# Moving the out-projection, the residual, the mean and the squares of three of four row chunks into the last two elements of each cross attention

## The chip, the cores and the metric

The kernel runs on one core of a Trainium2 chip. The metric is device time in microseconds (us) of one execution; the median of several runs is compared. Engines are named as in the profile: PE is TensorE (its weight loads stand apart as PEld), DVE is VectorE, ACT is ScalarE, POOL is GpSimd, SP is the engine that issues the transfers.

## The reference, cut to what matters

The reference is a decoder of two layers on x (32 batch elements, 56 rows, width 128) with a context of 1500 keys for each element. Every sublayer is pre-norm with a residual:

```python
x = x + self_attn0(layernorm(x))        # linear attention
x = x + cross_attn0(layernorm(x), ctx)  # 16 heads, softmax over 1500 keys, out @ Wo.T + bo
x = x + experts(layernorm(x))           # 8 experts, the best 2 weighted
x = x + retention(layernorm(x))
x = x + cross_attn1(layernorm(x), ctx)
x = x + feed_forward(layernorm(x))      # gelu, width 512
# layernorm(x) = (x - mean(x)) / sqrt(var(x) + 1e-5), over the 128 features
```

What matters here is the seam behind each of the two cross attentions: out-projection, residual, then mean, variance and scale of the next layernorm.

## The kernel before, in words

x lies transposed, 128 features on the partitions and all 1792 rows on the free axis, and is worked on in four chunks of 448 rows (`CHUNKS`, `CW`), which are 8 batch elements each. Each engine has its own program; the order on an engine is the order written, and semaphores tie the engines together.

A cross attention walks over the 32 batch elements with `element_loop`. One call `element(it, h)` with number `local` does the scores of element `local`, the softmax and the products with the values of element `local - 1`, and the end of element `local - 2`. So there are two calls more than elements: in call 32 (`B`) only the softmax of element 31 and the end of element 30 are left, in call 33 only the end of element 31. The calls -1 to 1 and 30 to 33 are written out apart from the loop, so `peeled(local, B)` marks code that exists in call 32 alone.

In call 32, PE and ACT take turns. `turned_score(u)` (12 matmuls, L512) fills three PSUM banks, ACT's `exponent(u)` (L855) empties them, and only then can `turned_score(u + 1)` run. Between the turns PE has `turn_max` (L519), `spread_sums` (L534) and `weigh_values` (L527). Behind `exponent(7)` come `weigh_values(1, 0)` and `weigh_values(1, 1)`. In call 33 ACT's `copy_outs` (L868) takes the sums, `spread_sums` spreads the denominators, and DVE's `finish` (L1116 to L1120) divides and writes cT, counted in `fin_done`.

Only then does the seam begin. PE waits for all 32 `fin_done`, runs the out-projection (L709, L710: two fp32 matmuls of 448 columns for each chunk, on PSUM banks 0, 1, 2 and 4), DVE adds bias and residual (`add_projection`, L1031, counted in `x_updated`), and `norm(k)` follows:

```python
for c in range(CHUNKS):                    # PE: mean of a chunk, by a matmul with 1/128 (L407)
    ready(c); mm(bank(c)[:, :CW], w["ones_mean"][:], x[:, cs(c)], ...)
                                           # DVE: cen = x - mean (L1021); ACT: sq = cen * cen (L825)
pe.wait_ge(S["table_ready"], (k + 4) // 3) # POOL has written the variance weights into `outs`
for c in range(CHUNKS):                    # PE: variance, 8 matmuls of 224 columns into one bank (L413)
    pe.wait_ge(S["sq_ready"], CHUNKS * k + c + 1); ...
```

Then ACT takes the square root of all variances at once (L827), DVE the reciprocal (L1023), PE widens it (L424) and DVE scales (L1026). ACT's `norm` begins with a 1x1 square root (`early`, L822), so that the table of the square root is loaded ahead of need. An fp32 matmul stands in the trace as two weight loads and two matmul records, so "x4" under L709 or L710 is two matmuls.

Of the kernel before, what the change touches and what calls it, by code (L numbers as in the profile page):

```python
# [25 lines left out]
CHUNKS = 4  # L26
# [34 lines left out]
DOUBLES = (slice(0, 2), slice(2, 4))  # L61
NEAR_PAIRS = 3
VROWS = UW // GROUPS
SPREAD = VROWS * GROUPS
# [21 lines left out]
def build(nc, d):  # L86

    ctx = ExitStack()
    with ctx:
# [309 lines left out]
        def _(pe):  # L399
            mm = nc.tensor.matmul  # L400

            def norm(k, ready, meanwhile=None):


                for c in range(CHUNKS):
                    ready(c)
                    mm(bank(c)[:, :CW], w["ones_mean"][:], x[:, cs(c)], start=True, stop=True).then_inc(S["mean_ready"], 1)  # L407
                pe.wait_ge(S["table_ready"], (k + 4) // 3)
                for c in range(CHUNKS):
                    pe.wait_ge(S["sq_ready"], CHUNKS * k + c + 1)  # L410
                    for g in range(2 * c, 2 * c + 2):
                        first = SPREAD - VROWS * (g + 1)
                        r = mm(bank(4)[0:UW, :GW], group_mean[:, first:first + UW], sq[:, g * GW:(g + 1) * GW],  # L413
                               start=(g == 0), stop=(g == GROUPS - 1))
# [81 lines left out]
            def cross(layer, k):  # L496
# [35 lines left out]
                def spread_sums(at):  # L532
# [3 lines left out]
                    r.then_inc(S["den_ready"], 1)  # L536

                def project_k(j, cp, at):
                    project_keys(layer, j, cp, ring[:, at, :])
# [33 lines left out]
                def element(it, h):  # L573
# [10 lines left out]
                    if live(local, -1):  # L584
                        pe.wait_ge(S["exp_done1"], b)
                        turned_score(2, 1 - h)
                    if live(local, 0, 1):
                        pe.wait_ge(S["max_done00"], b + 1)
                        if peeled(local, 1):
                            pe.wait_ge(S[f"ctx_in{h}"], ctx_loads(layer, it, h, 0))  # L590
                        project_v(0, h, 2)
# [11 lines left out]
                    if live(local, -1):  # L603
                        pe.wait_ge(S["exp_done2"], b)
                        turned_score(3, 1 - h)
                    if live(local, 0):
                        pe.wait_ge(S["max_done02"], b + 1)
# [12 lines left out]
                    if live(local, -1):  # L620
                        pe.wait_ge(S["exp_done3"], b)
                        turned_score(4, 1 - h)
                    if live(local, 0, 1):
                        pe.wait_ge(S["max_done11"], b + 1)
# [36 lines left out]
                    if live(local, -1):  # L661
                        pe.wait_ge(S["exp_done6"], b)
                        turned_score(7, 1 - h)
                    if live(local, 0):
                        pe.wait_ge(S["max_done10"], b + 1)
# [41 lines left out]
                pe.wait_ge(S["fin_done"], B * (layer + 1))  # L707
                for c in range(CHUNKS):
                    mm(bank(c)[:, :CW], wt["wo"][:, 0, :], cT[:, 0, cs(c)], start=True, stop=False)  # L709
                    mm(bank(c)[:, :CW], wt["wo"][:, 1, :], cT[:, 1, cs(c)], start=False, stop=True).then_inc(S["proj_ready"], 1)  # L710

# [96 lines left out]
            cross(0, 1)  # L808
            norm(2, x_after(X_A0))
            experts(2)  # L810
# [3 lines left out]
            cross(1, 4)  # L814
            norm(5, x_after(X_A1))
            feed_forward(5)
# [3 lines left out]
        def _(act):  # L820
            def norm(k):
                nc.scalar.activation(early[:], w["eps"][0:1, :], ACT.Sqrt)  # L822
                for c in range(CHUNKS):
                    act.wait_ge(S["cen_ready"], CHUNKS * k + c + 1)
                    nc.scalar.activation(sq[:, cs(c)], cen[:, cs(c)], ACT.Square).then_inc(S["sq_ready"], 1)  # L825
                act.wait_ge(S["var_ready"], k + 1)
                nc.scalar.activation(rstd, bank(4)[0:UW, :GW], ACT.Sqrt, bias=w["eps"][0:UW, :]).then_inc(S["std_ready"], 1)  # L827
# [24 lines left out]

            def cross(layer):
                def exponent(u):
# [42 lines left out]
                def element(it, h):  # L897
                    local = 2 * it + h
                    b = B * layer + local
                    if live(local, -2):  # L900
                        act.wait_ge(S["sums_done11"], b - 1)
# [90 lines left out]
            first_keys(0)  # L992
            cross(0)
            norm(2)
            weights(act, "w_moe")
# [4 lines left out]
            first_keys(1)  # L1000
            cross(1)
            norm(5)
            weights(act, "w_ffn")
# [4 lines left out]
        def _(dve):  # L1008
# [8 lines left out]

            def norm(k):
                for c in range(CHUNKS):
                    dve.wait_ge(S["mean_ready"], CHUNKS * k + c + 1)  # L1020
                    V.tensor_tensor(cen[:, cs(c)], x[:, cs(c)], bank(c)[:, :CW], ALU.subtract).then_inc(S["cen_ready"], 1)  # L1021
                dve.wait_ge(S["std_ready"], k + 1)
                V.reciprocal(rstd, rstd).then_inc(S["rstd_ready"], 1)  # L1023
# [3 lines left out]

            def add_projection(p, bias):
                for c in range(CHUNKS):
                    dve.wait_ge(S["proj_ready"], CHUNKS * p + c + 1)  # L1030
# [39 lines left out]

            def cross(layer, p):
                weights(dve, f"w_cross{layer}")
# [49 lines left out]
                def element(it, h):  # L1122
# [9 lines left out]
                    if live(local, 0):  # L1132
# [4 lines left out]
                        dve.wait_ge(S["s_ready11"], b + 1)  # L1137
                        maxima(1, 1, h, DOUBLES[0])
                    if live(local, -2):
                        dve.wait_ge(S["den_ready"], b - 1)  # L1140
                        finish(b - 2, local - 2, 3)
                    if live(local, 0):
                        dve.wait_ge(S["s_ready12"], b + 1)
# [118 lines left out]
            norm(1)  # L1262
            cross(0, 1)
            norm(2)
            experts()
            norm(3)
            retention()
            norm(4)
            cross(1, 2)
            norm(5)  # L1270
            feed_forward()
# [207 lines left out]
```

## Time and profile before

| what | value |
|---|---|
| median of 3 runs | 1846.46 us (1843.46 to 1851.38) |
| the profiled execution, its own time | 1844.4 us |
| its span, from first to last instruction | 1842.5 us |
| busy: PE, DVE, ACT, POOL | 1707.9, 1294.8, 1197.5, 871.8 us |
| mean granted clock of PE | 0.969 of full |
| start of the out-projection, layer 0 and layer 1 | 836.97 and 1795.53 us |
| start of the square root behind it | 851.02 and 1809.58 us |

The span is what the trace covers; the execution's own time is 1.9 us longer. The two seams are the stretches from 836.97 to 851.02 us and from 1795.53 to 1809.58 us. A granted clock of 1.00 is 2.4 GHz and one of 0.50 is 1.2 GHz.

### The profile page before, as it was taken

How to read it: one execution, taken by the hardware profiler on the slowest of the kernel's cores; microseconds unless marked ns; L12 is line 12 of the kernel's file. 1: busy time of each engine (PE TensorE's matmuls, PEld its weight loads, DVE VectorE, ACT ScalarE, POOL GpSimd, SP SyncE). 2: the span in 40 equal slices, each digit the busy share in tenths (PEclk: the TensorE clock that was granted, in tenths of full speed). 3: DMA queues.
4: the chain of work that ended last, by engine and by line, in shares of the span. 5: the costliest groups of instructions: out<-in, count | busy, mean ns of one | idle time of the engine just before them, and what ended most of it. 6: DMA issues, size and time to landing. Idle time of an engine off the chain costs nothing.

```text
span 1842.5 us, 60129 instructions
## 1 busy us (share of the span) xinstructions
PE 1707.9 (93%) x25568; PEld 1205.1 (65%) x25568; DVE 1294.8 (70%) x2281; ACT 1197.5 (65%) x1782; POOL 871.8 (47%) x369
## 2 busy tenths in 40 slices
PE   7878999999999999986899869999999999999978
PEld 5746777777777777764344636777777777777764
DVE  5677777878787787863233377778787787877852
ACT  2137777777777777771333237777777777777763
POOL 3155555566666555620000255666666555666600
PEclk9889999999999999997899979999999999999999
DMA  3055555555555555530000065555555555555510
GB/s 93 1 137 131 147 145 139 133 133 145 149 143 140 145 144 133 134 98 1 0 0 33 1 162 136 135 133 146 148 144 142 145 143 133 133 138 150 129 48 20
DMA packets 80361, 207.88 MB, mean 113 GB/s; under 512 B 17577, under 2 KB 20657, under 8 KB 80049
## 3 DMA queue, kind: packets, MB, share of 16 engines
q1 hardware_dynamic: 80304, 207.07, 44.5%
q8 instruction: 43, 0.70, 0.2%
q14 instruction: 14, 0.11, 0.0%
HBM read 54.51 MB, written 0.92 MB: 30 GB/s over the span
## 4 chain that ended last, share of the span: by engine, by line
PE 43%; POOL 38%; ACT 11%; DVE 3%; issue 3%; POOLq 0%; DMA 0%; ACTq 0%; DVEq 0%; SPq 0%; PEldq 0%
POOL kT L1307 10%; POOL kroom L1315 10%; PE sums L527 9%; POOL kroom L1311 9%; POOL kroom L1303 9%; ACT kT L842 6%; PE turned L512 6%; PE ring L506 4%; PE ring L486 4%; PE ring L480 4%; PE sums L731 3%; ACT qstack L861 2%; PE turned L743 2%; ACT pT L855 1%; DVE bankmax L1098 1%
## 5 line engine op out<-in xcount | busy, mean ns | idle before, releaser
L1098 DVE TENSOR_REDUCE bankmax<-ring 128x2 f32<-128x1000 f32 x768 | 893.8, 1196 | 247.2 <-PE ring L506 247.2
L855 ACT ACTIVATE pT<-turned 128x1344 f32<-128x1344 f32 x512 | 660.7, 1290 | 187.8 <-PE turned L512 179.3
L1303 POOL TENSOR_TENSOR kroom<-kT,w_zero 128x1500 bf16<-128x1500 f32 x64 | 171.9, 2686 | 527.8 <-ACT kT L842 527.8
L512 PEld LDWEIGHTS turned<-qstack,kstack 128*128 128x128 bf16 x6144 | 332.2, 98 | 125.8 <-issue 75.4
L512 PE MATMUL turned<-qstack,kstack 128*128 128x112 bf16 x6144 | 390.8, 214 | 18.7 <-ACT pT L855 17.9
L527 PE MATMUL sums<-pT,v 128*32 128x112 f32 x12288 | 347.1, 261 | 12.1 <-ACT qstack L861 5.6
L527 PEld LDWEIGHTS sums<-pT,v 128*32 128x32 f32 x12288 | 285.7, 110 | 88.8 <-issue 57.1
L506 PE MATMUL ring<-kstack,qstack 64*64 64x500 bf16 x3072 | 288.2, 398 | 46.0 <-DVE bankmax L1098 29.1
L861 ACT CAST qstack<-sums 2x224 bf16<-2x224 f32 (+1 forms) x512 | 171.3, 334 | 82.8 <-PE sums L519 79.7
L486 PE MATMUL ring<-w_c_wv,ctx_room 128*128 128x128 f32 x1488 | 212.1, 286 | 0.0
L1315 POOL TENSOR_TENSOR kroom<-kT,kroom 128x1500 bf16<-128x1500 f32 x64 | 194.4, 3037 | 9.2 <-POOL kroom L1311 0.5
L1307 POOL TENSOR_TENSOR kT<-kT,kroom 128x1500 f32<-128x1500 f32 x64 | 194.3, 3036 | 5.0
L480 PE MATMUL ring<-ctx_room,w_c_wk 128*128 128x500 f32 x372 | 190.1, 620 | 1.8 <-DVE pT L1080 1.1
L486 PEld LDWEIGHTS ring<-w_c_wv,ctx_room 128*128 128x128 f32 x1488 | 182.2, 193 | 13.8 <-issue 13.8
L1311 POOL TENSOR_TENSOR kroom<-kT,w_zero 128x1500 bf16<-128x1500 f32 x64 | 172.0, 2688 | 9.2 <-POOL kT L1307 0.5
L506 PEld LDWEIGHTS ring<-kstack,qstack 64*64 64x64 bf16 x3072 | 86.6, 104 | 135.5 <-issue 90.0
L842 ACT ACTIVATE kT<-ring,w_c_bk 128x500 f32<-128x500 f32 x186 | 119.6, 675 | 30.7 <-POOL kroom L1315 17.4
L1296 POOL TENSOR_TENSOR qstack<-qall,w_mask 128x896 bf16<-128x896 f32 (+1 forms) x64 | 107.5, 1680 | 13.5 <-ACT qall L895 13.5
L878 ACT COPY v<-ring 128x512 f32<-128x512 f32 x186 | 101.6, 546 | 10.1 <-PE ring L486 2.1
L1367 POOL COPY pT<-cT 128x224 f32 x8 | 3.0, 373 | 201.2 <-PEq L761 186.4
L1217 DVE TENSOR_TENSOR pT<-pT,ring 128x448 f32<-128x448 f32 x64 | 36.9, 618 | 81.8 <-PE ring L746 81.8
L480 PEld LDWEIGHTS ring<-ctx_room,w_c_wk 128*128 128x128 f32 x372 | 61.9, 193 | 45.4 <-issue 36.9
(214 smaller groups left out, 1423.3 us busy)
## 6 DMA issues: line engine op xcount, KB each, us to landing
kstack<-kroom SPq DMA_DIRECT2D x768, 187.5 KB, 3.7
ctx_room<-ctxT_dram SPq DMA_DIRECT2D x64, 750.0 KB, 5.5
qall<-cT SPq DMA_DIRECT2D x12, 336.0 KB, 6.3
kroom<-m_w_dram SPq DMA_DIRECT2D x1, 1024.0 KB
ctx_room<-m_w_dram SPq DMA_DIRECT2D x1, 1024.0 KB
x<-xT_dram SPq DMA_DIRECT2D x2, 448.0 KB, 4.2
outT_dram<-x SPq DMA_DIRECT2D x4, 224.0 KB, 1.9
kroom<-f_w_dram SPq DMA_DIRECT2D x2, 256.0 KB, 3.5
```

What stands on the lines that cost most here:

```text
L480: mm(to[:, :KCW], w[f"c{layer}_wk"][:], ctx_t[cp][:, j * KCW:(j + 1) * KCW], start=True, stop=True).then_inc(S[f"k_ready{j}"], 1)
L486: r = mm(to[0:KW, t * D:(t + 1) * D], ctx_t[cp][:, at:at + KW], w[f"c{layer}_wv"][:], start=True, stop=True)
L506: r = mm(ring[at:at + HR, banks.start + u, :KCW], qroom[h][rows, columns:columns + HR], kstack[rows, h, of_pair, j * KCW:(j + 1) * KCW], s ...
L512: r = mm(turned_scores[0:KW, kt // TPC, kt % TPC * UW:(kt % TPC + 1) * UW], kstack[:, h, u, AT[kt]:AT[kt] + KW], qstack[h][:, u, :, :], st ...
L527: m = mm(pv_sums[VW * c:VW * (c + 1), r, :], v[hp][:, kt, u, :], pT[:, u, kt, :], start=(kt == 0), stop=(kt == KT - 1))
L842: nc.scalar.activation(kT[:, j * KCW:(j + 1) * KCW], at[:, :KCW], ACT.Identity, bias=w[f"c{layer}_bk"][:]).then_inc(S[f"k_done{j}"], 1)
L855: nc.scalar.activation(pT[:, u].rearrange("p t q -> p (t q)").rearrange("p (j c) -> p j c", j=KC), turned_scores[0:KW, :, :TPC * UW], ACT. ...
L1098: V.tensor_reduce(bankmax[:, at:at + 2, j], ring[:, banks, :KCW], AX.X, ALU.max).then_inc(S[f"max_done{i}{j}"], 1)
L1303: G.tensor_tensor(kpart[0], kT[:], zero(KEYS), ALU.add).then_inc(S["k_part0"], 1)
L1307: G.tensor_tensor(kT[:], kT[:], kpart[0], ALU.subtract).then_inc(S["k_rest"], 1)
L1311: G.tensor_tensor(kpart[1], kT[:], zero(KEYS), ALU.add).then_inc(S["k_part1"], 1)
L1315: G.tensor_tensor(kpart[2], kT[:], kpart[1], ALU.subtract).then_inc(S["k_part2"], 1)
```

## The change

For chunks 0, 1 and 2 (`EARLY = 3`; batch elements 0 to 23, which are long finished), the work ahead of the variance is moved into calls 32 and 33. On PE the out-projection of chunk 0 comes behind `turned_score(2)` of call 32, that of chunk 1 behind `turned_score(3)`, that of chunk 2 behind `turned_score(4)`, and the three means behind `turned_score(7)`, ahead of `weigh_values(1, 0)`. DVE adds chunk 0 ahead of `finish` of element 30 and chunks 1 and 2 behind it, and centers the three chunks in call 33 ahead of the last `finish`. ACT does the 1x1 square root (and so the table load) and the three squares at the beginning of call 33, ahead of `copy_outs`. Behind the last `fin_done` the out-projection, the residual, the mean and the square of chunk 3 are left, and the variance of all four chunks. No transfer and nothing on POOL or SP changes; nothing in the loop over the elements changes.

```diff
+EARLY = 3
# PE
+            def mean(c):
+                mm(bank(c)[:, :CW], w["ones_mean"][:], x[:, cs(c)], start=True, stop=True).then_inc(S["mean_ready"], 1)
+
+            def norm(k, ready, meanwhile=None, meant=0):
-                for c in range(CHUNKS):
+                for c in range(meant, CHUNKS):
                     ready(c)
-                    mm(bank(c)[:, :CW], w["ones_mean"][:], x[:, cs(c)], start=True, stop=True).then_inc(S["mean_ready"], 1)
+                    mean(c)
...
+                def project_out(c):
+                    mm(bank(c)[:, :CW], wt["wo"][:, 0, :], cT[:, 0, cs(c)], start=True, stop=False)
+                    mm(bank(c)[:, :CW], wt["wo"][:, 1, :], cT[:, 1, cs(c)], start=False, stop=True).then_inc(S["proj_ready"], 1)
+
+                def early_mean(c):
+                    pe.wait_ge(S["x_updated"], (X_A1 if layer else X_A0) + c + 1)
+                    mean(c)
...
                         turned_score(2, 1 - h)
+                    if peeled(local, B):
+                        pe.wait_ge(S["max_done30"], b)
+                        project_out(0)
...
                         turned_score(3, 1 - h)
+                    if peeled(local, B):
+                        pe.wait_ge(S["max_done32"], b)
+                        project_out(1)
...
                         turned_score(4, 1 - h)
+                    if peeled(local, B):
+                        project_out(2)
...
                         turned_score(7, 1 - h)
+                    if peeled(local, B):
+                        for c in range(EARLY):
+                            early_mean(c)
...
                 pe.wait_ge(S["fin_done"], B * (layer + 1))
-                for c in range(CHUNKS):
-                    mm(bank(c)[:, :CW], wt["wo"][:, 0, :], cT[:, 0, cs(c)], start=True, stop=False)
-                    mm(bank(c)[:, :CW], wt["wo"][:, 1, :], cT[:, 1, cs(c)], start=False, stop=True).then_inc(S["proj_ready"], 1)
+                project_out(EARLY)
...
# ACT
+            def squares(k, chunks):
+                for c in chunks:
                     act.wait_ge(S["cen_ready"], CHUNKS * k + c + 1)
                     nc.scalar.activation(sq[:, cs(c)], cen[:, cs(c)], ACT.Square).then_inc(S["sq_ready"], 1)
+
+            def norm(k, squared=0):
+                if not squared:
+                    nc.scalar.activation(early[:], w["eps"][0:1, :], ACT.Sqrt)
+                squares(k, range(squared, CHUNKS))
...
                 def element(it, h):
                     local = 2 * it + h
                     b = B * layer + local
+                    if peeled(local, B + 1):
+                        nc.scalar.activation(early[:], w["eps"][0:1, :], ACT.Sqrt)
+                        squares(k, range(EARLY))
                     if live(local, -2):
                         act.wait_ge(S["sums_done11"], b - 1)
...
# DVE
+                    if peeled(local, B):
+                        add_early(0)
+                    if peeled(local, B + 1):
+                        center(k, range(EARLY))
                     if live(local, -2):
                         dve.wait_ge(S["den_ready"], b - 1)
                         finish(b - 2, local - 2, 3)
+                    if peeled(local, B):
+                        add_early(1)
+                        add_early(2)
...
+                def add_early(c):
+                    dve.wait_ge(S["bias_out"], layer + 1)
+                    add_projection(p, bias_out, range(c, c + 1))
+
                 element_loop(dve, element)
-                dve.wait_ge(S["bias_out"], layer + 1)
-                add_projection(p, bias_out)
+                add_projection(p, bias_out, range(EARLY, CHUNKS))
```

The calls become `norm(2, ..., meant=EARLY)`, `norm(5, ..., meant=EARLY)` on PE, and `norm(2, EARLY)`, `norm(5, EARLY)` on ACT and DVE; DVE's `norm` centers only the chunks from `EARLY` on.

## Rows read from the trace of the kernel before

**Rows 1.** The page, part 1: busy time, share of the span and instructions

```profile
PE 1707.9 (93%) x25568; PEld 1205.1 (65%) x25568; DVE 1294.8 (70%) x2281; ACT 1197.5 (65%) x1782; POOL 871.8 (47%) x369
```

**Rows 2.** The chain of waits at the seam of layer 0: start, us, what

```profile
830.20 1.30 ACT pT L855
...
834.12 0.61 ACT outs L868 x2
...
836.97 1.72 PE ring L709 x2
838.68 1.49 PE ring L710 x2
...
844.95 2.25 PE ring L407 x6
...
847.95 3.04 PE turned L413 x16
851.02 0.46 ACT pT L827
```

**Rows 3.** The chain of waits at the seam of layer 1

```profile
1795.53 1.14 PE ring L709 x2
...
1809.58 0.46 ACT pT L827
```

**Rows 4.** Windows of 1 us, both layers: busy (instructions) by engine, clock, DMA

```profile
820.00:821.00 1.00, 0.19 (x4) 0.19 (x5) 0.00 (x0) 0.99 (x3) 0.00 (x0) 1.00 0.00 0
...
837.00:838.00 1.00, 1.00 (x2) 0.59 (x3) 0.00 (x0) 0.00 (x0) 0.32 (x3) 0.58 0.00 0
838.00:839.00 1.00, 1.00 (x2) 0.41 (x2) 0.00 (x0) 0.00 (x0) 0.00 (x0) 0.50 0.00 0
...
840.00:841.00 1.00, 1.00 (x3) 0.50 (x2) 0.68 (x1) 0.00 (x0) 0.00 (x0) 0.72 0.00 0
...
1796.00:1797.00 1.00, 1.00 (x3) 0.52 (x2) 0.00 (x0) 0.00 (x0) 0.00 (x0) 0.65 0.00 0
...
1799.00:1800.00 1.00, 1.00 (x3) 0.40 (x3) 0.00 (x0) 0.00 (x0) 0.00 (x0) 0.64 0.00 0
```

**Rows 5.** Groups of instructions by line and form, 831.5 to 859 us

```profile
L407 PE MATMUL ring<-x,w_ones_mean 128*128 128x448 f32 x6 | 2.4, 539 | 0.0
L825 ACT ACTIVATE pT<-pT 128x448 f32<-128x448 f32 x4 | 2.3, 577 | 10.7 <-DVE pT L1021 10.7
...
L1031 DVE SCALAR_TENSOR_TENSOR x<-ring,bias_out,x 128x448 f32<-128x448 f32 x3 | 2.1, 684 | 5.2 <-PE ring L710 5.2
...
L1021 DVE TENSOR_TENSOR pT<-x,ring 128x448 f32<-128x448 f32 x3 | 1.9, 621 | 0.3
```

**Rows 6.** The timeline of layer 1: weight loads and matmuls behind DVE's scaling

```profile
1814.83 0.38 PEld L795 LDWEIGHTS ring<-cT,kroom 128*128 128x128 f32 x2
1815.02 2.42 PE L795 MATMUL ring<-cT,kroom 128*128 128x448 f32 x6
```

**Rows 7.** The timeline of call 32, layer 0: PE's idle time ahead, in brackets

```profile
820.81 0.76 PE L512 MATMUL turned<-qstack,kstack 128*128 128x112 bf16 x12 [1.23 <-ACT pT L855]
...
822.96 0.76 PE L512 MATMUL turned<-qstack,kstack 128*128 128x112 bf16 x12 [0.89 <-ACT pT L855]
...
825.10 0.76 PE L512 MATMUL turned<-qstack,kstack 128*128 128x112 bf16 x12 [1.28 <-ACT pT L855]
...
831.54 2.51 PE L527 MATMUL sums<-pT,v 128*32 128x112 f32 x96 [1.38 <-ACT pT L855]
```

**Rows 8.** The timeline behind `copy_outs`, layer 0: ACT

```profile
834.73 1.28 ACT L822 ACT_TABLE_LOAD   x1
...
836.02 0.20 ACT L822 ACTIVATE early<-w_eps 1x1 f32<-1x1 f32 x1
```

**Rows 9.** The timeline of call 33, layer 0: DVE and POOL

```profile
835.50 0.87 DVE L1116 RECIPROCAL ring<-ring 128x112 f32<-128x112 f32 x1 [11.99 <-PE ring L534]
...
837.21 0.11 POOL L1282 MEMSET outs<- 128x14 f32 x1
```

More of the change, by code:

```diff
@@ L400, in _ @@
             mm = nc.tensor.matmul
-            def norm(k, ready, meanwhile=None):
-                for c in range(CHUNKS):
+            def mean(c):
+                mm(bank(c)[:, :CW], w["ones_mean"][:], x[:, cs(c)], start=True, stop=True).then_inc(S["mean_ready"], 1)
+            def norm(k, ready, meanwhile=None, meant=0):
+                for c in range(meant, CHUNKS):
                     ready(c)
-                    mm(bank(c)[:, :CW], w["ones_mean"][:], x[:, cs(c)], start=True, stop=True).then_inc(S["mean_ready"], 1)
+                    mean(c)
                 pe.wait_ge(S["table_ready"], (k + 4) // 3)
@@ L808, in _ @@
             cross(0, 1)
-            norm(2, x_after(X_A0))
+            norm(2, x_after(X_A0), meant=EARLY)
             experts(2)
@@ L814, in _ @@
             cross(1, 4)
-            norm(5, x_after(X_A1))
+            norm(5, x_after(X_A1), meant=EARLY)
             feed_forward(5)
@@ L820, in _ @@
         def _(act):
-            def norm(k):
-                nc.scalar.activation(early[:], w["eps"][0:1, :], ACT.Sqrt)
-                for c in range(CHUNKS):
+            def squares(k, chunks):
+                for c in chunks:
                     act.wait_ge(S["cen_ready"], CHUNKS * k + c + 1)
                     nc.scalar.activation(sq[:, cs(c)], cen[:, cs(c)], ACT.Square).then_inc(S["sq_ready"], 1)
+            def norm(k, squared=0):
+                if not squared:
+                    nc.scalar.activation(early[:], w["eps"][0:1, :], ACT.Sqrt)
+                squares(k, range(squared, CHUNKS))
                 act.wait_ge(S["var_ready"], k + 1)
@@ L851, in first_keys, with cross @@
                     copy_keys(layer, j, bank(FIRST_BANKS[j]))
-            def cross(layer):
+            def cross(layer, k):
                 def exponent(u):
@@ L992, in _ @@
             first_keys(0)
-            cross(0)
-            norm(2)
+            cross(0, 2)
+            norm(2, EARLY)
             weights(act, "w_moe")
@@ L1000, in _ @@
             first_keys(1)
-            cross(1)
-            norm(5)
+            cross(1, 5)
+            norm(5, EARLY)
             weights(act, "w_ffn")
@@ L1016, in own, with center, norm @@
                 dve.wait_ge(S["dve_step"], step[0])
-            def norm(k):
-                for c in range(CHUNKS):
+            def center(k, chunks):
+                for c in chunks:
                     dve.wait_ge(S["mean_ready"], CHUNKS * k + c + 1)
                     V.tensor_tensor(cen[:, cs(c)], x[:, cs(c)], bank(c)[:, :CW], ALU.subtract).then_inc(S["cen_ready"], 1)
+            def norm(k, centered=0):
+                center(k, range(centered, CHUNKS))
                 dve.wait_ge(S["std_ready"], k + 1)
@@ L1026, in norm, with add_projection @@
                     V.tensor_tensor(xn[:, cs(c)], cen[:, cs(c)], bank(5 + c % 2)[:, :CW], ALU.mult).then_inc(S["xn_ready"], 1)
-            def add_projection(p, bias):
-                for c in range(CHUNKS):
+            def add_projection(p, bias, chunks=range(CHUNKS)):
+                for c in chunks:
                     dve.wait_ge(S["proj_ready"], CHUNKS * p + c + 1)
@@ L1069, in linear_attention, with cross @@
                 add_projection(0, w["a0_bo"])
-            def cross(layer, p):
+            def cross(layer, p, k):
                 weights(dve, f"w_cross{layer}")
@@ L1262, in _ @@
             norm(1)
-            cross(0, 1)
-            norm(2)
+            cross(0, 1, 2)
+            norm(2, EARLY)
             experts()
@@ L1268, in _ @@
             norm(4)
-            cross(1, 2)
-            norm(5)
+            cross(1, 2, 5)
+            norm(5, EARLY)
             feed_forward()
```

## The prediction

> **What bounds the kernel now.** I read the page first, then the chain of waits at both seams, then windows of 1 us, groups by line, and the timeline of calls 32 and 33. The page says that PE is busy for 93% of the span [rows 1], but that is a mean over the loop, which the change doesn't touch. What counts is who sets the end of the seam. The chain answers: from the first matmul of the out-projection at 836.97 us to the square root at 851.02 us it is PE alone, without a gap: out-projection, means, variance [rows 2]. That is 14.05 us, and layer 1 has the same 14.05 us, from 1795.53 to 1809.58 [rows 3]. DVE and ACT follow PE there and cost nothing except at its end.
>
> The seam doesn't run at full clock. In layer 0 the granted clock of a window reads 0.58, then 0.50, then 0.72 [rows 4]. So it falls at 837.16 (0.16 us at full and 0.84 at half make 0.58) and is back at 840.56. In layer 1 it falls at 1796.30 and is back at 1799.72 in the same way. A matmul of 448 columns takes 2.25 / 3 = 0.75 us at 2.4 GHz and 1.49 us at 1.2 GHz [rows 2]. The out-projection's 8 matmuls thus take 7.8 us and not 6.0.
>
> **What is taken out of the seam.** Six of 8 out-projection matmuls and three of four means leave. DVE's adds and centers and ACT's squares of those chunks leave too, but they lie under PE's chain. What remains becomes serial, since PE must now wait for DVE between the out-projection of chunk 3 and its mean, with nothing else to do. Prices: a matmul's weights need 0.19 us ahead of it (1815.02 - 1814.83) [rows 6]. An out-projection record or mean record lasts 0.54 us where the next follows at 0.375, so 0.16 us stick out at the end of a row of them. The add takes 0.68, a center 0.62, a square 0.58 us [rows 5]. For a hand-over between engines I take 0.05 us: at the end of the seam PE's piece of the chain ends at 847.95 + 3.04 = 850.99 and ACT starts at 851.02 [rows 2].
>
> At full clock, from the first weight load behind `fin_done`: weights 0.19, two matmuls 1.50, tail 0.16, hand-over 0.05, add 0.68, hand-over 0.05, weights 0.19, mean 0.75, then the variance. Its 16 records take 3.04 us from the chain [rows 2], and 0.16 sticks out behind them. The sum is 6.8 us. Chunk 3's center and square (0.16 + 0.05 + 0.62 + 0.05 + 0.58 = 1.5 us behind its mean) don't add to it: PE has the 12 variance records of chunks 0 to 2 to do meanwhile, 12 / 16 of 3.04 = 2.3 us. If the work on chunk 3 took 0.8 us longer, it would show. The variance also waits for POOL's table. POOL starts with `fin_done` as well and is done at 837.32 [rows 9], 0.35 us into the seam, while the variance comes at 3.6: no wait.
>
> With the clock as it was, falling 0.2 us into the seam in layer 0, the two matmuls take 3.0 us and the seam 8.3. In layer 1 it falls 0.77 us in: 1.5 of four records are done, the other 2.5 cost 0.375 us more each, the mean 0.2 more, so 7.95 us. I take these two values, because what PE does ahead of the seam (the last products, a gap, the spread, a gap) stays as it was. No dip at all gives 6.8 twice.
>
> **What is put into calls 32 and 33.** Six matmuls and three means are 9 x 0.75 = 6.75 us of PE for each layer. They are not free, since PE and ACT take turns there: only PE's idle time ahead of each turn hides them. In the first gap PE is idle for 1.23 us, in the second 0.89, in the third 1.28, ahead of `weigh_values(1, 0)` 1.38 [rows 7]. To each I add 0.16 us, because the busy time counts the tail of the last matmul, under which the next stream can run. A pair of matmuls with its weights needs 0.19 + 1.50 = 1.69 us. So the first gap is overrun by 0.30, the second by 0.64, the third by 0.25 us. The three means need 0.19 + 2.25 = 2.44 against 1.54: 0.90 over. Together the end of the elements comes 2.1 us later. It would be 1.3 if every weight load went under the matmul ahead of it (4 x 0.19 less), and 6.75 with no cover at all. I take 2.1, as the idle rows are from this very place.
>
> Whatever waits behind the new instructions: `turn_max(2)` and `turn_max(3)` stand behind an out-projection now, and ACT's copy of their rows is due only after an `exponent` of 1.30 us [rows 2], so it comes at about the time the next turn needs anyway. The spread of element 30 is later by 2.0 us (0.30 and 1.69) and DVE with it, but DVE has 11.99 us of idle time ahead of the last `finish` [rows 9], enough for three adds (2.1), one `finish` and three centers (1.9). The waits on `x_updated` for the means are over some 4 us before PE comes to them.
>
> On ACT `copy_outs` now queues behind the table load (1.28 us), the 1x1 square root (0.20) [rows 8] and three squares (3 x 0.58). These end 3.2 us after `exponent(7)`. PE needs, from the same moment, 0.9 us of means that are left over and 2.51 us of products [rows 7], 3.4 us. So the queue is clear with 0.2 us to spare and I cost it at nothing. Before, the load lay under the spread and `finish`; that cover is gone, and each microsecond beyond 0.2 that ACT takes there delays the seam by as much.
>
> A rule of the Trainium skill speaks against that margin. First the row: the table load starts at 834.73, ends at 836.01, and the next instruction starts at 836.02 [rows 8], so nothing but 1.28 us is seen. The Trainium skill (page "ScalarE: Activation LUTs", section "What ACT_TABLE_LOAD costs") has each switch of a set cost a drain of about 1.38 us on top, 2.66 us in all. By that, as an estimate from this page, `copy_outs` would be 1.2 us late in each layer. The row shows no such drain, so the sum goes without it.
>
> **The sum.** Before, 2 x 14.05 = 28.1 us. After, 8.3 + 7.95 = 16.25 in the seams and 2 x 2.1 = 4.2 in the calls. The gain is 28.1 - 16.25 - 4.2 = 7.65 us. The profiled execution took 1844.4 us (1.9 more than its span), and would take 1836.8. The median shown is 2.1 us above it; from it the forecast is 1846.46 - 7.65 = 1838.8 us, 0.41% less. A measurement of this kernel can't tell less than about 0.5% (9.2 us) from no change.
>
> **The rivals.**
> - *The clock stays up.* What speaks for it: the fall came at another place of each seam, and with 9 matmuls filling gaps PE is busier ahead of it. Against: the gaps right before the seam remain. Then both seams take 6.8: 28.1 - 13.6 - 4.2 = 10.3 us, 1836.2. With a dip in one layer it is about 9.
> - *ACT's queue takes the place of the stall.* `copy_outs` is held by late squares or by a longer switch of the table. At 1.2 us late in each layer, a gain of 5.2 us is left, 1841.3; if the gaps hide nothing of the means either (1.4 more each), 2.5 us are left, 1844. Against it: rows 8 show no longer switch.
> - *Slower: the clock is low from call 32 to the square root.* Its place is the stretch in which PE now alternates between short bursts and waits for DVE. All nine moved matmuls then take 1.49 us, 9 x 0.74 = 6.7 us more, and the seam costs 6.8 + 1.5 + 0.75 + 3.04 = 12.1. For each layer that is 2.1 + 6.7 + 12.1 - 14.05 = 6.85 us lost, 13.7 in all: 1860. It decides from 5.2 us of low clock cost in each layer on (half of the 10.3 us without a dip), about seven matmuls at half. For it: the clock did fall twice at the seams. Against it: in call 32 it reads 1.00 even in a window in which PE is busy for 0.19 us [rows 4], and the change only adds work there.
>
>   The Trainium skill (page "TensorE: Matmul & The Clock Gate", section on the HAM clock gate) says that the low level is the default and that activity lifts it. The fall behind the gaps of both seams agrees; the full clock of call 32 shows that turns like these are activity enough.
> - *The change does nothing.* The next stage would have to start at a fixed time, for a transfer or POOL. Against: no window of rows 4 shows any transfer, and the chain runs through the seam without one. 1846.
>
> **How the numbers follow.** The forecast (dips as before, or one of them) has 0.52, the clock that stays up 0.20, ACT's queue 0.17, no effect 0.06, slower 0.05. The forecast's own range is 1835.5 (one dip and weights hidden) to 1842 (2 us more in the gaps, or the queue at 1 us each). The range for 8 in 10: at the low end no dip and all weights hidden, 2 x (14.05 - 6.8 - 1.3) = 11.9, so 1834.6, and 2.5 us lower, since the three runs shown differ by 8 us; 1832. At the high end the queue and uncovered means, 1844, and 0.5 for the same reason. Faster by over 0.5% means a gain above 9.2 us: all of the second case and two fifths of the first, 0.40. Slower by over 0.5% has 0.04, nearly all of the slower case. The rest, 0.56, lies within.
>
> **What would show it.** Right: in call 32 two matmuls each behind `turned_score(2)`, (3) and (4), the exponents drifting later by 0.3, 0.9 and 1.2 us in all, `copy_outs` 2.1 us later against `turned_score(2)` than before, straight behind PE's last product; from the last out-projection to the square root 6.8 to 8.3 us with one PE gap of about 1 us, ahead of the mean. Wrong: ACT's squares ending after the products; a PE gap ahead of the variance for chunk 3's square or for POOL; a granted clock of 0.50 over most of the seam, or the next stage losing what the seam gave.

## The result and the profile after

The changed kernel takes 1834.95 us (median of 6 runs, 1831.61 to 1839.9) against 1845.08 us for the kernel before beside it (6 runs, 1842.79 to 1851.38). The ratio is 0.9938 with a 95% interval of 0.9921 to 0.9954: 0.62% or some 10 us faster. The forecast was 1838.8 us, 0.41% faster. So the way and the place were right, and the gain was about a third larger. A change within 0.5% had been held likelier (0.56) than a larger gain (0.40); the median shows the larger gain, and the interval reaches down to 0.46%.

The page of the changed kernel, part 1, answers to [rows 1]:

```profile
PE 1711.7 (93%) x25568; PEld 1210.2 (66%) x25568; DVE 1295.0 (70%) x2281; ACT 1197.5 (65%) x1782; POOL 871.8 (47%) x369
```

Nothing is to be seen there: the same number of instructions on each engine and shares that differ by at most one point. The chain of waits at the seam of layer 0 shows the change, against [rows 2]. L543 and L544 are the out-projection now, L404 the mean, L417 the variance, L852 the square root; L516, L531 and L893 are `turned_score`, `weigh_values` and `copy_outs`, L1062 is the add and L845 the square:

```profile
834.22 2.32 PE ring L404 x6
836.54 2.48 PE sums L531 x96
839.04 0.61 ACT outs L893 x2
...
841.90 1.02 PE turned L543 x2
842.91 0.77 PE turned L544 x2
843.71 0.69 DVE x L1062
844.44 1.02 PE turned L404 x2
845.46 3.04 PE turned L417 x16
848.53 0.46 ACT pT L852
```

And of layer 1, against [rows 3]:

```profile
1797.11 1.02 PE turned L543 x2
...
1803.74 0.46 ACT pT L852
```

The seam, from its first weight load (841.89, 1797.10) to the square root, is 6.64 us in both layers, where it was 14.05. The chain passes through DVE once, for the last add, as foreseen. In front of it now stand three means (834.22) that the old chain had behind `fin_done`.

The timeline of call 32 and 33 shows what was paid for that, against [rows 7 to 9] (the number in brackets is the engine's idle time ahead):

```profile
822.55 0.98 PE L543 MATMUL ring<-cT,w_c_wo 128*128 128x448 f32 x2
...
824.22 0.75 PE L516 MATMUL turned<-qstack,kstack 128*128 128x112 bf16 x12
...
826.80 0.75 PE L516 MATMUL turned<-qstack,kstack 128*128 128x112 bf16 x12
...
829.06 0.75 PE L516 MATMUL turned<-qstack,kstack 128*128 128x112 bf16 x12
...
834.06 2.48 PE L404 MATMUL ring<-x,w_ones_mean 128*128 128x448 f32 x6
...
836.47 2.51 PE L531 MATMUL sums<-pT,v 128*32 128x112 f32 x96
836.86 0.20 ACT L926 ACTIVATE early<-w_eps 1x1 f32<-1x1 f32 x1
836.97 1.49 ACT L845 ACTIVATE pT<-pT 128x448 f32<-128x448 f32 x3
839.04 0.60 ACT L893 ACTIVATE outs<-sums,w_own 128x112 f32<-128x112 f32 x2 [0.58 <-PE sums L531]
```

PE shows no idle time any more ahead of these three turns. From `turned_score(2)`, at 821.95 here and 818.66 before, the next turns start 2.27, 4.85 and 7.11 us later, where it was 2.15, 4.30 and 6.44. `copy_outs` comes after 17.09 us instead of 15.46. So 1.63 us were paid (1.65 in layer 1). ACT has its squares done early and waits 0.58 us for PE's sums.

From `turned_score(2)` to the square root both layers took 32.36 and 32.35 us before and take 26.58 us now: 5.78 us each, 11.5 in all. The two profiled executions differ by less, 1844.4 against 1839.9. The difference (after less before) at marks along the way tells why:

| mark | before | after | difference |
|---|---|---|---|
| first `exponent` of layer 0 | 139.79 | 143.85 | +4.06 |
| `turned_score(2)` of call 32, layer 0 | 818.66 | 821.95 | +3.29 |
| square root, layer 0 | 851.02 | 848.53 | -2.49 |
| first gating matmul of the experts | 858.89 | 856.41 | -2.48 |
| first `exponent` of layer 1 | 1099.44 | 1099.36 | -0.08 |
| `turned_score(2)` of call 32, layer 1 | 1777.23 | 1777.16 | -0.07 |
| square root, layer 1 | 1809.58 | 1803.74 | -5.84 |
| first matmul of the feed-forward | 1815.02 | 1810.64 | -4.38 |

4.06 us were lost in the first 140 us, in code that the change doesn't touch; over all the profiles on record this mark lies between 138.4 and 151.8 us. The reason was not followed. Of the rest, 2.4 us were given back between the experts' gating and layer 1, and 1.46 in the widening of layer 1. The clock was low in both. Windows of 1 us of the changed kernel, as in [rows 4]:

```profile
843.00:844.00 1.00, 0.67 (x2) 0.00 (x0) 0.29 (x1) 0.00 (x0) 0.00 (x0) 1.00 0.00 0
...
851.00:852.00 1.00, 1.00 (x4) 0.88 (x4) 0.00 (x0) 0.00 (x0) 0.00 (x0) 0.50 0.00 0
...
1807.00:1808.00 1.00, 1.00 (x4) 0.89 (x3) 0.62 (x1) 0.00 (x0) 0.00 (x0) 0.50 0.00 0
```

In the seam the clock is full, where before it fell in both layers. It falls behind the variance instead, in the widening of both layers; before it did so only in layer 0. From the square root to the end of the last scaled chunk it takes 7.73 and 7.72 us now, and took 7.72 and 6.26 before. In the first experts it came back later than before: four matmuls of the experts' first product take 3.35 us in this execution,

```profile
884.76 3.35 PE L764 MATMUL turned<-cT,kroom 128*128 x4
```

where the same four (L743 then) took 1.77 us before. Whether the change sets this isn't shown: from the first gating matmul to layer 1 it takes 242.95 us here and 240.55 before, but 243.64 and 240.53 in two more profiles of the changed kernel (changed_again_a and _b, below).

### The profile page after: what moved, and what is told of

Its sections match the earlier page's. It is cut to its first block, busy times and chain, and to the rows that moved or that the text cites. A ratio compares the mean times of both kernels' runs of the same rounds, so it can differ in the third digit from the quotient of the medians.

```text
span 1838.1 us, 60133 instructions
## 1 busy us (share of the span) xinstructions
PE 1711.7 (93%) x25568; PEld 1210.2 (66%) x25568; DVE 1295.0 (70%) x2281; ACT 1197.5 (65%) x1782; POOL 871.8 (47%) x369
## 4 chain that ended last, share of the span: by engine, by line
PE 44%; POOL 38%; ACT 10%; DVE 3%; issue 3%; POOLq 0%; DMA 0%; ACTq 0%; SPq 0%; DVEq 0%; PEldq 0%
POOL kT L1348 10%; POOL kroom L1356 10%; PE sums L531 10%; POOL kroom L1352 9%; POOL kroom L1344 9%; ACT kT L867 6%; PE turned L516 6%; PE ring L510 4%; PE ring L490 4%; PE ring L484 4%; PE sums L752 3%; ACT qstack L886 2%; PE turned L764 2%; DVE bankmax L1129 1%; PE turned L417 1%
## 5 line engine op out<-in xcount | busy, mean ns | idle before, releaser
L516 PEld LDWEIGHTS turned<-qstack,kstack 128*128 128x128 bf16 x6144 | 331.4, 98 | 117.5 <-issue 75.3
L516 PE MATMUL turned<-qstack,kstack 128*128 128x112 bf16 x6144 | 389.6, 213 | 12.1 <-ACT pT L880 11.5
L531 PE MATMUL sums<-pT,v 128*32 128x112 f32 x12288 | 347.2, 261 | 9.7 <-ACT qstack L886 5.6
L531 PEld LDWEIGHTS sums<-pT,v 128*32 128x32 f32 x12288 | 285.7, 110 | 87.6 <-issue 58.4
L903 ACT COPY v<-ring 128x512 f32<-128x512 f32 x186 | 101.6, 546 | 10.1 <-PE ring L490 2.2
```

The lines of the kernel that those rows point to most:

```text
L516: r = mm(turned_scores[0:KW, kt // TPC, kt % TPC * UW:(kt % TPC + 1) * UW], kstack[:, h, u, AT[kt]:AT[kt] + KW], qstack[h][:, u, :, :], st ...
L531: m = mm(pv_sums[VW * c:VW * (c + 1), r, :], v[hp][:, kt, u, :], pT[:, u, kt, :], start=(kt == 0), stop=(kt == KT - 1))
```

## The experiments

Theory A: the seam is PE's chain. What is moved saves what it took there, except where PE would wait for DVE anyway; there it is free in either place. What is moved in costs by how far it overruns PE's gaps. Theory B: every matmul taken out saves its 0.75 us. Theory C: a good part of the gain is the clock, which fell in both seams before and in none after. "Stretch" is the time from `turned_score(2)` of call 32 to the square root, and "widening" that from the square root to the end of the last scaled chunk, each read from the timeline, layer 0 / layer 1:

| kernel | `copy_outs` behind `turned_score(2)` | seam | stretch | widening |
|---|---|---|---|---|
| before | 15.46 / 15.45 | 14.05 / 14.05 | 32.36 / 32.35 | 7.72 / 6.26 |
| changed | 17.09 / 17.10 | 6.64 / 6.64 | 26.58 / 26.58 | 7.73 / 7.72 |
| projection_only | 16.22 / 16.23 | 9.35 / 9.49 | 28.42 / 28.57 | 6.26 / 6.26 |
| early_1 | 15.68 / 15.68 | 11.57 / 11.79 | 30.10 / 30.32 | 6.27 / 7.72 |
| early_2 | 16.12 / 16.11 | 9.70 / 9.83 | 28.67 / 28.80 | 7.84 / 6.26 |
| mean_in_finish_gap | 16.34 / 16.34 | 6.64 / 6.63 | 25.83 / 25.82 | 7.72 / 7.75 |
| squares_twice | 17.82 / 17.83 | 9.54 / 6.63 | 30.18 / 27.27 | 6.27 / 7.84 |
| before_clock_held | 15.46 / 15.46 | 12.35 / 12.36 | 30.66 / 30.66 | 6.26 / 7.84 |
| clock_held_widening | 17.10 / 17.10 | 6.63 / 6.63 | 26.58 / 26.58 | 6.26 / 6.26 |
| both_held | 16.34 / 16.35 | 6.63 / 6.63 | 25.82 / 25.83 | 6.27 / 6.26 |
| changed_again_a | 17.10 / 17.10 | 6.63 / 6.63 | 26.58 / 26.58 | 6.26 / 7.73 |
| changed_again_b | 17.09 / 17.10 | 8.06 / 6.63 | 28.00 / 26.58 | 6.27 / 7.72 |
| held_through_gating | 16.35 / 16.34 | 6.63 / 6.64 | 25.83 / 25.83 | 6.27 / 6.26 |

| kernel | median, us | before beside it | ratio, 95% interval |
|---|---|---|---|
| projection_only | 1835.51 | 1845.28 | 0.9941 (0.9923 to 0.9959) |
| early_1 | 1842.44 | 1845.28 | 0.9986 (0.9969 to 1.0002) |
| early_2 | 1836.10 | 1845.28 | 0.9945 (0.9929 to 0.9962) |
| mean_in_finish_gap | 1834.89 | 1845.28 | 0.9939 (0.9923 to 0.9956) |
| before_clock_held | 1843.19 | 1846.33 | 0.9987 (0.9977 to 0.9998) |
| clock_held_widening | 1829.47 | 1846.33 | 0.9906 (0.9890 to 0.9922) |
| both_held | 1829.95 | 1846.33 | 0.9910 (0.9895 to 0.9924) |
| held_through_gating | 1829.36 | 1846.28 | 0.9903 (0.9879 to 0.9927) |

Runs of one kernel spread over 2 to 17 us, so differences of 1 us are read from the stretches and not from the medians.

**projection_only.** The means, centers and squares go back behind the last out-projection (shortened; the comments say where the lines stood):

```diff
-                    if peeled(local, B):           # PE, behind turned_score(7)
-                        for c in range(EARLY):
-                            early_mean(c)
-                    if peeled(local, B + 1):       # ACT; DVE's center(k, range(EARLY)) too
-                        nc.scalar.activation(early[:], w["eps"][0:1, :], ACT.Sqrt)
-                        squares(k, range(EARLY))
```

> Only the out-projections and adds of chunks 0 to 2 stay in call 32; the three means, centers and squares go back behind the last out-projection, and the 1x1 square root behind copy_outs. From turned_score(2) of call 32 to the square root the kernel before takes 32.36 us, the changed one 26.58. Theory A (the seam is PE's chain, and work that PE does while it would wait for the last add is free): the three means fill that wait of 0.94 us, so the seam is 7.85 us against 6.64, and the 0.87 us that the means cost ahead of weigh_values(1, 0) come back: 26.9 us in all, 0.3 slower than the changed kernel in each layer. Theory B (each matmul taken out of the seam saves its 0.75 us): the seam is 8.9 and the stretch 28.0. In time: A 1836 us (ratio to before 0.994), B 1838 (0.9955).

The stretch took 28.42 us, which is near neither 26.9 nor 28.0, because the clock fell in this seam. The chain of waits of layer 0 has no gap:

```profile
838.77 1.86 PE turned L543 x2
840.63 1.41 PE turned L544 x2
842.04 2.25 PE ring L404 x6
844.30 0.75 PE turned L404 x2
845.05 3.04 PE turned L417 x16
```

Two matmuls of the out-projection take 3.27 us and not 1.8, so the fall cost 1.5 us, and 9.35 - 1.5 is 7.85: theory A's seam. By B it would be 8.9 + 1.5 = 10.4. PE never waits for the last add, because the three means (842.04) lie there. So at equal clock moving means and squares too is worth 0.3 us in each layer, and the out-projection nearly all of the rest. As they ran, the difference is 1.8 to 2.0 us in each layer, since the clock fell in both seams here and in neither seam of the changed kernel's profile. The time, 0.9941 against the change's 0.9938, can't tell the two apart.

**early_1 and early_2.** `EARLY = 1` and `EARLY = 2`, the later out-projections back in the seam (shortened; their calls and adds in call 32 are gone too):

```diff
-EARLY = 3
+EARLY = 1   # or 2
-                project_out(EARLY)
+                for c in range(EARLY, CHUNKS):
+                    project_out(c)
```

> Only chunk 0 is early. Theory A: its out-projection fits the first gap but for 0.12 us, its mean fits the gap ahead of weigh_values(1, 0), and the seam holds three out-projections 4.5, three means 2.25 and the variance 3.2 without a wait: 10.1 us at full clock, 11.6 if the clock falls in it as before. The stretch from turned_score(2) to the square root is 28.5 us (30.0 with the fall). Theory B: the seam is 6.64 + 2 x 2.25 = 11.1 at full clock and the stretch 29.5. In time: A 1838.5 us (0.996), B 1840 (0.997).

> Chunks 0 and 1 are early. Theory A: the gaps are overrun by 0.12, 0.43 and 0.05 us. In the seam the mean of chunk 2 lies in the wait for the last add: two out-projections 3.1, wait 0.94, mean and variance 4.1: 8.15 us, and the stretch from turned_score(2) to the square root is 27.1 us, 0.5 more than the changed kernel. So the third chunk would be worth 0.5 us in each layer and the second 1.4, the first 3.8. Theory B: 6.64 + 2.25 = 8.9 and 27.9. In time: A 1836 us (0.9945), B 1837.5 (0.9955).

The clock fell in all four seams. early_1 has 11.57 and 11.79 us (A with the fall: 11.6; B: 11.1 without, 12.6 with it). `copy_outs` is only 0.22 us later than before: a single out-projection and a single mean do hide in the gaps. early_2 has 9.70 and 9.83: its two matmuls at the head of the seam take 3.33 us instead of 1.8, and without these 1.5 us it is 8.2 (A: 8.15, B: 8.9). The chain of early_2 shows the mean of chunk 2 in the wait for the last add:

```profile
843.21 0.75 PE ring L404 x2
843.96 0.03 issue
843.99 1.02 PE turned L404 x2
```

So with the fall taken out the stretch is 28.6 us with one early chunk, 27.1 with two and 26.6 with three. The kernel before would need 30.7 at full clock (before_clock_held, below). The first chunk is then worth 2.1 us in each layer, the second 1.5 and the third 0.5; the 3.8 us that the expectation gave the first one reckoned the kernel before with a fall and early_1 without one. The times stand in this order (0.9986, 0.9945, 0.9938), but those of two and three chunks can't be told apart, and early_1's interval includes no change.

**mean_in_finish_gap.** One mean moves from the crowded gap to an empty one; its center goes behind DVE's last add, its square behind `copy_outs` (shortened to PE's part):

```diff
-                        for c in range(EARLY):
+                        for c in range(2):
                             early_mean(c)
...
                         spread_sums(3)
+                        if peeled(local, B + 1):
+                            early_mean(2)
```

> As the change, but the mean of chunk 2 moves from ahead of weigh_values(1, 0) to behind the last spread_sums, where PE waits 1.5 us for finish; its center and square come behind finish and copy_outs. Theory A: the 0.87 us that the three means cost ahead of weigh_values(1, 0) shrink to 0.1, the seam stays 6.64, and the stretch from turned_score(2) to the square root is 25.8 us, 0.8 less than the changed kernel. Rival: the center of chunk 2, now behind the last add on DVE, delays the variance, and the seam grows by 0.6 or more, so that the stretch stays at 26.4 or above. In time: 1833.5 us against 1835 (ratio to before 0.993).

The stretch is 25.83 us, 0.75 less than the changed kernel's, as theory A has it; the seam stayed at 6.64. The timeline of layer 0 shows the mean (833.96) in PE's wait for `finish`, of which 0.73 us are left, and ACT with 0.30 us to spare:

```profile
832.77 0.60 ACT L896 ACTIVATE outs<-sums,w_own 128x112 f32<-128x112 f32 x2 [0.30 <-PE sums L532]
...
833.96 0.93 PE L405 MATMUL ring<-x,w_ones_mean 128*128 128x448 f32 x2
...
835.62 1.02 PE L544 MATMUL turned<-cT,w_c_wo 128*128 128x448 f32 x2 [0.73 <-DVE cT L1154]
```

In the median (0.9939) 1.5 us in all do not show.

**squares_twice.** More work in ACT's queue ahead of `copy_outs`:

```diff
+                        for c in range(EARLY):
+                            act.wait_ge(S["cen_ready"], CHUNKS * k + c + 1)
+                            nc.scalar.activation(qT[:, cs(c)], cen[:, cs(c)], ACT.Square)
                         squares(k, range(EARLY))
```

> The changed kernel with three further squares (same input, written to an unused place) on ACT ahead of the three that count, in call 33. In the changed kernel ACT is idle for 0.58 us ahead of copy_outs. If ACT's queue holds copy_outs from there on, as the prediction's rival has it, the extra 1.5 us make it 0.9 us late, no more and no less: copy_outs 18.0 us behind turned_score(2) against 17.1, the seam itself 6.64 as before, or 8.0 to 8.3 with a fall of the clock. If the margin is larger than the idle time shows, nothing moves.

`copy_outs` came 0.73 us later in both layers, and straight behind the last square. Three further squares cost 1.40 us (847.10 - 845.70), less the margin of 0.58 is 0.82:

```profile
845.70 1.49 ACT L929 ACTIVATE pT<-pT 128x448 f32<-128x448 f32 x3
847.10 1.49 ACT L845 ACTIVATE pT<-pT 128x448 f32<-128x448 f32 x3
848.50 0.56 ACT L893 ACTIVATE outs<-sums,w_own 128x112 f32<-128x112 f32 x2
```

So the queue does hold `copy_outs`, from about the margin on that the idle time shows. The seam of layer 0 took 9.54 us here, more than the 8.0 to 8.3 expected for a fall, with the clock low for most of it: a seam of this form can be met by a fall. PE was idle ahead of the spread for 1.41 us instead of 0.72. The kernel ran once, in 1852.19 us, which says little: its first `exponent` came only at 151.8 us, some 8 us later than in any other profile.

**before_clock_held.** Nothing is moved; PE gets work that nobody reads:

```diff
                         spread_sums(3)
+                        if peeled(local, B + 1):
+                            for c in range(2):
+                                mm(bank(5)[:, :CW], w["ones_mean"][:], x[:, cs(c)], start=True, stop=True)
```

> The kernel before with nothing moved, but two further matmuls of 448 columns, whose result nobody reads, behind the last spread_sums, while PE waits 1.5 us for finish. Theory (the fall of the clock at the seam comes from PE's idle time ahead of it): the clock stays at full, the seam is 12.5 us against 14.05, the stretch from turned_score(2) to the square root 30.9 against 32.36, and the kernel is about 3 us faster in all, 1842. Rival (the fall depends on the moment alone): the seam stays near 14. It also tells how much of the change's gain is clock: by the theory 1.5 of the 5.8 us in each layer, so that the move alone is worth 4.3.

The clock stayed full in both seams: 12.35 us instead of 14.05. The chain of layer 0, with the two further matmuls first:

```profile
833.43 1.52 PE turned L622 x4
834.95 1.00 PE ring L712 x2
...
844.22 3.04 PE turned L413 x16
847.26 0.02 issue
847.28 0.46 ACT pT L830
```

The kernel became 0.13% faster (0.9987, interval below 1). So filling one wait ahead of the seam is enough to keep the fall out of it, and the fall costs 1.7 us in each layer. In the widening of layer 1 the clock fell here (7.84 us) and not before. At equal clock the change is worth 30.66 - 26.58 = 4.1 us in each layer.

**changed_again_a and changed_again_b.** The changed kernel unaltered.

> The changed kernel, unaltered, for two more of its seams. The forecast held that the clock falls in the seam as it did before; in the changed kernel's profile and in clock_held_widening, whose seams are the same, it did in none of four (6.64 us each). Theory L (whether a fall meets the seam is a matter of the moment at which the idle time comes): over this run and the next some of the four seams take 8.0 to 8.5 us with a clock of 0.50 in them. Theory M (the three means that now run right ahead of the last products keep it up): all four take 6.64.

> The same kernel once more, for two further seams: theory L 8.0 to 8.5 us in one or more of the four of these two runs, theory M 6.64 in all.

Three of these four seams took 6.63 us, one 8.06 (the runs took 1837.23 and 1834.28 us). Windows of changed_again_b at that seam, which begins at 838.85:

```profile
838.00:839.00 1.00, 0.15 (x1) 0.15 (x1) 0.76 (x3) 0.00 (x0) 0.14 (x2) 0.67 0.00 0
839.00:840.00 1.00, 1.00 (x2) 0.59 (x3) 0.00 (x0) 0.00 (x0) 0.21 (x3) 0.50 0.00 0
840.00:841.00 1.00, 1.00 (x2) 0.44 (x2) 0.00 (x0) 0.00 (x0) 0.00 (x0) 0.50 0.00 0
841.00:842.00 1.00, 1.00 (x2) 0.00 (x0) 0.00 (x0) 0.00 (x0) 0.00 (x0) 0.62 0.00 0
```

Theory M, that the three means protect every seam, is refuted by this one. With the changed kernel's profile it is one fall in six seams. But the moment alone doesn't account for the record either. At all eight seams with fewer than three means ahead of them (before, projection_only, early_1, early_2) the clock fell. With three means ahead of the last products it fell in two of ten (the changed kernel's six, clock_held_widening, squares_twice). So the fall is rarer with the three means; why it comes in one such seam and not in the next isn't shown. Where it misses the seam it comes later: of the six widenings four took 7.7 us and two 6.26.

**clock_held_widening and both_held.** The same filling behind the variance; both_held is mean_in_finish_gap with it:

```diff
                 r.then_inc(S["var_ready"], 1)
+                if meant:
+                    for c in range(2):
+                        mm(bank(c)[:, :CW], w["ones_mean"][:], x[:, cs(c)], start=True, stop=True)
```

> The changed kernel with two further matmuls of 448 columns, whose result nobody reads, behind the variance, while PE waits 2.1 us for square root and reciprocal. In the changed kernel the clock falls in the widening of both layers, and from the square root to the last scaled chunk it takes 7.73 us; in layer 1 of the kernel before it took 6.26 at full clock. Theory: with the gap filled the clock stays at full there, 6.3 us in both layers, 2.8 us saved in all if layer 0's next stage gives nothing back: 1832 us, ratio to before 0.992. Rival: the two matmuls end after the reciprocal and delay the widening, and it stays at 7 or more. The seam is 6.64, or 8.0 to 8.3 where the clock falls in it.

> The mean of chunk 2 in the last gap ahead of the seam, as in the run mean_in_finish_gap, and the two further matmuls behind the variance. If the two effects add: from turned_score(2) to the square root 25.8 us without a fall of the clock in the seam, from there to the last scaled chunk 6.3 us. Against the changed kernel 0.75 and 1.45 us in each layer, 4.4 in all: 1830.5 us, ratio to before 0.992. If the clock falls later instead and takes it back, 1834 as the changed kernel.

The widening is 6.26 us in both layers of both kernels. The filling takes 1.67 of PE's wait, and 0.62 us are left, so it delays nothing (clock_held_widening, layer 0):

```profile
844.75 1.67 PE L422 MATMUL ring<-x,w_ones_mean 128*128 128x448 f32 x4
847.04 1.02 PE L431 MATMUL turned<-pT,w_ident 112*128 112x224 f32 x4 [0.62 <-DVE pT L1057]
```

At 0.9906 it beats both the kernel before and the changed one (0.9938; the intervals touch). The widenings explain 2.9 of these some 6 us; where the rest comes from isn't shown. both_held has the stretches of both parts, 25.82 and 6.27, but the same time, 0.9910: its 0.75 us in each layer are below what the medians can show.

**held_through_gating.** both_held with eight matmuls more, in PE's wait for the choice of experts:

```diff
                 r.then_inc(S["g_ready"], 1)
+                for c in range(8):
+                    mm(bank(1)[:, :CW], w["ones_mean"][:], x[:, cs(c % CHUNKS)], start=True, stop=True)
```

> both_held with eight further matmuls of 448 columns, whose result nobody reads, behind the gating matmuls of layer 0, while PE waits 10 us for DVE to pick the experts. In both_held the clock is at 0.50 from 855.9 us to 886.7, through the transposes and the first experts, and from the first gating matmul to the fourth group of down products behind it (888.98) it takes 35.9 us; in the kernel before, where the clock came back earlier, 32.7. If the clock holds: transposes 2.5 us and first experts 3 us shorter, some 30.5 us for that stretch, and 5 us less in all: 1825, ratio to before 0.9885. If the eight matmuls last longer than DVE's 10 us, or the clock falls again behind them while ACT copies (4 us), the stretch stays near 33 and the time near 1829.

The clock did not hold, so the second case of the expectation came. The matmul up to which it counts is the second row of down products behind the gating; it came 34.0 us after the first gating matmul (850.50 to 884.49), and the time, 0.9903, is that of both_held. The eight matmuls fit the wait, but the first experts are slow again:

```profile
853.63 7.96 PE L746 MATMUL ring<-x,w_ones_mean 128*128 128x448 f32 x16
...
871.94 1.85 PE L772 MATMUL ring<-cT,kroom 128*128 x2 [3.98 <-ACT kT L1000]
```

PE waits another 3.98 us for ACT's copies, and the clock is low again behind that wait. It had fallen twice before that: in the eight matmuls themselves, behind the gating's matmuls of 8 columns, and in the transposes behind the 2.18 us of wait that were left (0.50 from 864 to 867). So a filling did not hold the clock here:

```profile
855.00:856.00 1.00, 1.00 (x3) 0.41 (x2) 0.00 (x0) 1.00 (x1) 0.00 (x0) 0.50 0.00 0
```

## Why the prediction was right or wrong

- **What bounds the seam:** right. It was PE's chain, and of its 14.05 us some 1.7 were the fall of the clock, as the 7.8 us against 6.0 of the out-projection had said.
- **What is left of the seam, 6.8 us at full clock:** 6.64 measured in five of the six seams of the changed kernel. Chunk 3's center and square lie under the variance of the other chunks, and POOL's table (done at 842.25) comes 3 us ahead of need, as said.
- **"I take these two values", 8.3 and 7.95 us with a fall of the clock in both seams:** this step failed. The reason given, that PE does the same ahead of the seam as before, is true of the last products and the two gaps behind them, and before_clock_held shows that filling one of these gaps keeps the fall away. But the 1.38 us of idle time ahead of the last products are gone, as the three means lie there now. With these three means the fall came in one of the changed kernel's six seams, where with fewer it came in eight of eight; why it is rarer stays open. The size for that case was near (8.06). Mostly the fall came in the widening, which the sum had left alone, and took 1.46 us back in layer 1; so the prediction's own sign of being wrong, that the next stage loses what the seam gave, came true in part. Thus the rival "the clock stays up" (1836.2) was nearest to the 1834.95, though the clock didn't stay up but fell elsewhere.
- **What is put in, 2.1 us in each layer:** mis-sized, 1.64. By gap 0.12, 0.43, 0.12 and 0.87 us were overrun, where 0.30, 0.64, 0.25 and 0.90 had been reckoned, and 0.1 was added at ACT's copy of the row maxima, which the text had as free. The term that was off is mainly the weights' 0.19 us for each pair: the load starts while `turned_score` still runs (the first out-projection record starts at 822.55, ahead of `exponent(2)` at 822.75).
- **ACT's queue, costed at nothing:** right, with more room than said (0.58 us and not 0.2), because three squares in a row take 1.49 us and not 1.74. That it costs nearly one for one beyond the margin is shown by squares_twice (0.73 of 0.82 us).
- **The longer switch of tables:** the table load ends at 836.85 and the next instruction starts at 836.86, as it did before. The drain that the Trainium skill adds (page "ScalarE: Activation LUTs", section "What ACT_TABLE_LOAD costs") is not seen where the load has moved to either.
- **The slower rival:** the clock stayed at full in call 32, in each of the profiles. The Trainium skill's rule (page "TensorE: Matmul & The Clock Gate", section on the HAM clock gate), that activity lifts the throttle, agrees with before_clock_held (12.35 against 14.05 us) and clock_held_widening (6.26 against 7.7 us).
- **The sum:** with the measured terms it is 28.1 - 2 x 6.64 - 2 x 1.64 = 11.5 us. In the two profiled executions 1.46 us of this went in the widening of layer 1 and 2.4 behind the experts' gating, which leaves 7.7. That this is nearly the 7.65 forecast, and that the rival's 10.3 is nearly the 10.1 between the medians, is partly luck in both cases, since where the clock falls, in the seam, the widening or the experts, differs from run to run.

## What to carry to other kernels

A chain that one engine fills without a gap is shortened by moving its early parts into that engine's gaps elsewhere, and the price is the overrun of each gap, read one by one. The first part moved is worth most: as soon as the rest of the chain must wait for another engine, what fills that wait is free where it is. Look at the granted clock behind short waits of TensorE as well, since work moved out of a stretch leaves it thinner; filling the wait was worth more here (1.46 us in a widening where the clock had fallen) than the last chunk moved (0.5 us).

## What the runs showed of the hardware that had not been expected

After short waits the clock fell. Ahead of the seam of the kernel before, PE was idle for 0.72 and 1.50 us, with a spread of 0.70 us between (and for 1.38 us ahead of the last products); behind the variance it was idle for 2.1 us. The first two waits, in layer 0:

```profile
834.77 0.70 PE L534 MATMUL ring<-outs,w_sel 128*128 128x112 f32 x4 [0.72 <-ACT outs L868]
...
836.97 1.72 PE L709 MATMUL ring<-cT,w_c_wo 128*128 128x448 f32 x2 [1.50 <-DVE cT L1120]
```

Such a fall did not follow each time: without a filling it came in 11 of 20 widenings. Two matmuls that nobody reads, put into the wait, kept the clock full in both seams (12.35 against 14.05 us) and in all six widenings (6.26 against up to 7.84 us) where they stood. Behind the gating eight such matmuls did not. With one useful matmul of 0.75 us in the last wait ahead of the seam, the clock stayed full in all six seams of mean_in_finish_gap, both_held and held_through_gating; as it also did in eight of ten with that matmul in its former place, this doesn't show that the new place is the cause.
